# When the third block's x is loaded over the first block's in an eight-core time-mixing layer

**Profile.** How to read it: one execution, slowest core, us unless ns; L and a number is a source line. 1 busy time by engine, 2 the same in 40 slices (tenths; PEclk the granted TensorE clock), 3 DMA queues, 4 the chain that set the end, 5 groups by cost and what they waited for, 6 DMA issues and landing times.

```text
span 1084.6 us, 19391 instructions; the slowest of 8 cores (1062.2 to 1084.6 us)
## 1 busy us (share of the span) xinstructions
PE 1003.5 (93%) x6342; PEld 654.7 (60%) x6342; DVE 622.8 (57%) x967; ACT 425.2 (39%) x783; POOL 84.1 (8%) x170
## 2 busy tenths in 40 slices
PE   6979999999999999889989899999999999899960
PEld 3646566666666666546656565666666666566630
DVE  5977893111113333534978878144555557877988
ACT  4877782334331111012245668511111122665340
POOL 2100001000001011100012000000000000000000
PEclk8988888889999999989989899999999999999985
DMA  9831509979997989992599615799989742200114
GB/s 221 166 105 20 97 3 136 233 169 193 218 218 138 199 163 208 209 235 114 135 216 197 141 35 105 168 200 198 198 176 208 153 106 68 83 1 2 72 59 182
DMA packets 51794, 155.89 MB, mean 144 GB/s; under 512 B 5744, under 2 KB 17136, under 8 KB 51696
## 3 DMA queue, kind: packets, MB, share of 16 engines
q0 software_dynamic: 18144, 66.07, 36.7%
q1 hardware_dynamic: 29520, 68.86, 22.1%
q10 hardware_dynamic: 4032, 19.73, 5.5%
HBM read 195.40 MB, written 21.10 MB: 200 GB/s over the span
## 4 chain that ended last, share of the span: by engine, by line
PE 72%; DVE 8%; issue 7%; DMA 6%; ACT 5%; SPq 1%; DVEq 1%; ACTq 1%; POOL 0%; POOLq 0%
PE ps L578 70%; DMA wsl<-wt_o 3%; DMA zb<-xB 3%; ACT aT L646 2%; DVE X L878 1%; DVE x4b L878 1%; PE ps L522 1%; PE ps L517 1%; SPq L340 1%; DVE x4a L878 1%; DVE S L949 1%; DVE S L952 1%; ACT aT L717 0%; ACT L632 0%; ACTq L781 0%
## 5 line engine op out<-in xcount | busy, mean ns | idle before, releaser
L578 PE MATMUL ps<-M,wsl 128*128 128x342 bf16 (+1 forms) x2304 | 360.9, 323 | 9.7 <-POOL M L476 8.9
L578 PEld LDWEIGHTS ps<-M,wsl 128*128 128x128 bf16 x2304 | 234.4, 102 | 136.0 <-issue 11.5
L578 PE MATMUL ps<-mb,wsl 128*128 128x342 bf16 (+2 forms) x1536 | 236.5, 318 | 17.2 <-ACT Xh L682 7.0
L578 PE MATMUL ps<-Xh,wsl 128*128 128x342 bf16 (+1 forms) x1536 | 222.9, 308 | 0.0
L578 PEld LDWEIGHTS ps<-mb,wsl 128*128 128x128 bf16 x1536 | 152.7, 100 | 101.4 <-issue 21.1
L578 PEld LDWEIGHTS ps<-Xh,wsl 128*128 128x128 bf16 x1536 | 149.4, 97 | 73.4 <-issue 0.2
L908 DVE TENSOR_TENSOR tmp<-ps,s_t 128x342 f32<-128x342 f32 (+1 forms) x48 | 24.5, 511 | 198.0 <-PE ps L578 198.0
L578 PE MATMUL ps<-Xh,w 128*128 128x342 bf16 (+1 forms) x768 | 112.9, 310 | 0.0
L578 PEld LDWEIGHTS ps<-Xh,w 128*128 128x128 fp8e4 x768 | 75.6, 98 | 37.8 <-issue 1.2
L672 ACT ACTIVATE r_t<-ps 128x342 f32<-128x342 f32 (+1 forms) x48 | 21.9, 457 | 147.5 <-PE ps L578 147.5
L1025 DVE TENSOR_TENSOR tmp<-ps,r_t 128x342 f32<-128x342 f32 (+1 forms) x48 | 24.5, 510 | 93.8 <-PE ps L578 93.8
(11 more groups left out here) (110 smaller groups left out, 854.3 us busy)
## 6 DMA issues: line engine op xcount, KB each, us to landing
ffst<-wt_ffn SPq DMA_DIRECT2D x56, 512.0 KB, 7.4
wsl<-wt_r POOLq DMA_DIRECT2D x18, 512.0 KB, 7.4
wsl<-wt_k POOLq DMA_DIRECT2D x18, 512.0 KB, 9.3
wsl<-wt_v POOLq DMA_DIRECT2D x18, 512.0 KB, 9.7
x1s<-X ACTq DMA_DIRECT2D x12, 688.0 KB, 14.1
xp<-x1s SPq DMA_DIRECT2D x48, 172.0 KB, 7.0
wsl<-wt_o POOLq DMA_DIRECT2D x16, 512.0 KB, 22.7
wsl<-wt_ck POOLq DMA_DIRECT2D x16, 512.0 KB, 14.9
```

Of the source, the lines that this page charges most:

```text
L578: mm = e.matmul(bank(key)[:, lo:W], lhs[:, k, :], rhs, start=(k == 0), stop=(k == CH - 1))
```

**Old kernel.**

| | before |
|---|---|
| median of three runs | 1094.24 us |
| the profiled execution's own time | 1086.15 us |
| its span, slowest core (core 5) | 1084.6 us |
| TensorE matmul busy | 1003.5 us (93%) |
| VectorE / ScalarE / GpSimd busy | 622.8 / 425.2 / 84.1 us |
| chain that ended last | PE 72%, DVE 8%, issue 7%, DMA 6%, ACT 5% |
| of it the transfers zb<-xB | 3% |

**Task.**

```python
h = layernorm(x, ln1_g, ln1_b);  hp = shift(h)          # x: (4, 2048, 2048) f32; shift: by one token
xr, xk, xv = (mu * h + (1 - mu) * hp for mu in (mu_r, mu_k, mu_v))
r = sigmoid(xr @ Wr.T);  k = xk @ Wk.T;  v = xv @ Wv.T  # all W: 2048 x 2048
ek = exp(u + k);  wkv = ek * v / (ek + 1e-8)
x1 = x + (r * wkv) @ Wout.T
h2 = layernorm(x1, ln2_g, ln2_b)                        # mixed again with its shift: xr2, xk2
y = x1 + sigmoid(xr2 @ cWr.T) * (relu(xk2 @ cWk.T) ** 2 @ cWv.T)
x3 = layernorm(x + y)
out = layernorm(x3 + x3 @ ternary(W_ffn).T + bias)      # ternary: clip(round(W / mean|W|), -1, 1) * mean|W|
```

**Change tried.** The one wait for all 48 mixing steps of the first block goes. In its place each of the eight loads waits for the value mixing of the two slices that it overwrites: pair 0 for step 34, pair 1 for step 36, up to pair 7 for step 48. The wait for GpSimd's copy of two columns (`s_zs1`) stays.

```diff
         for n in range(3):
             if n == 2:
-                e.wait_ge(s_l1, 48)
                 e.wait_ge(s_zs1, 1)
             for g in range(8):
+                if n == 2:
+                    e.wait_ge(s_l1, 32 + 2 * g + 2)
                 e.dma_start(out=xz(n, 2 * g, 2), in_=xB[n, :, 2 * g:2 * g + 2, :]).then_inc(s_x[n][g], 16)
```

**Effect.** The edit saved 2.6% of the run time.

| | before | after |
|---|---|---|
| median of four | 1094.58 us (1087.9 to 1097.41) | 1067.09 us (1066.57 to 1212.21) |
| ratio after/before, 95% interval | | 0.9736 [0.9702, 0.977] |
| profiled execution's own time | 1086.15 us | 1066.57 us |
| its span, slowest core | 1084.6 us (core 5) | 1065.0 us (core 0) |
| TensorE matmul busy on that core | 1003.5 us | 974.4 us |

One thing is needed to read these numbers: in some executions one or more pairs of cores run for a stretch at a lower granted TensorE clock, as one die did in the profiled execution of before and one die in one of the four of after (1212.21 us); the clocks of the four timed executions of before are not on record.

What follows compares the result with a forecast made beforehand. The prediction took TensorE to set the pace from the third block's statistics on, with ScalarE waiting for it and no load late. Its terms summed to 0 us on the path: 1093 us, 8 times in 10 between 1085 and 1099 us.

Steps and rivals of the forecast that it cites:

- The third block's x is already on time: 0 us on the path: Third block's squares and statistics, from 75.25 and 78.10 us: neither waits for the loads, so earlier loads gain 0 us.
- The base: The kernel before as starting point: forecast 1093 us with no measurable change, its three runs lying 7 us apart.
- Contention, at most 1 us: Burst of loads, 68 to 78 us: no weights wanted before about 120 us share it, so at most 1 us gained.
- The way to slower: From 54 to 68 us, transfers beside ScalarE's passes: a tenth more on 13.05 us, some 1.3 us, about 1096 us.

**Why the prediction was wrong.**

The forecast was no measurable change, 1093 us (1085 to 1099); 1067.09 us was measured.

**The main cause.** The change shortens nothing. It makes it rare that a pair of cores (0 and 1, 2 and 3, 4 and 5, 6 and 7) falls to a granted clock of 0.81 at about 77 us and stays there until about 239 us, which adds some 20 us to the slowest core. Before, TensorE sat idle at half clock (0.50) while no transfers ran, and then the last three units of the first block and a burst of 2.8 MB started together at 69 us. Over many executions, 38 of 216 pairs of the kernel before had a lowered clock and a span of 1079 to 1089 us, which on all six cores whose trace shows that fall goes with it (1081 to 1085 us); with the change it was 0 of 64. By executions it is 29 of 54 against 0 of 16. Three other ways of breaking the coincidence did much the same: the burst put back beside the early transfers (1 of 48 pairs), TensorE kept busy through the idle stretch by 48 matmuls of no use, with the transfers left as before (0 of 56), and the burst moved 10 us later (0 of 48). The change's eight waits, each asking for the last mixing step so that the burst leaves where it did before, brought it back (8 of 28).

The fall near 77 us need not be all of the 27 us measured. The clocks of the four timed executions of before are not on record; 1087.9 us fits this fall alone, but 1094 to 1097 us is more than such pairs span, and points to falls elsewhere: one traced at about 129 us left its pair at 1090.1 us.

**"The third block's x is already on time: 0 us on the path"** was right, at equal clock. Cores in pairs that kept their clock span 1062.7 us before and 1062.5 us with the change (means of 294 and 120 spans), and the executions near the fastest of either kernel give a ratio of 0.999 [0.9946, 1.0035].

**The base was wrong.** The forecast took the 1094 us of before for the kernel's own time and the 7 us between its runs for its noise. The cores told otherwise: four at 1062 to 1067 us with a mean granted clock of 0.96, four at 1083 to 1085 us with 0.93 to 0.94, in one execution of one program. That the slowest core was 18 us longer than the other die's cores, at a lower clock, should have been a term of the sum: 13 of 54 executions of the kernel before, with every pair's clock kept, take 1067.8 us (median).

**"Contention, at most 1 us"** is the step that failed. The forecast saw the burst taken out of a stretch where the DMA engines are 0.86 busy, and asked only whose transfers share it. No transfer was late; the price was on TensorE's clock, for which the sum had no term: 0.81 granted for some 160 us, where it comes, and about 20 us on the core's span (1083.5 us for the slowed die of before, against 1062.7 us where the clock was kept).

**The way to slower**, transfers that slow ScalarE's passes over the same space, did not show: on core 0 ScalarE is busy 13.85 us from 54 to 68 us both without and with the transfers.

**What stays open.** What the chip reacts to, no run shows; shown is that the fall near 77 us all but goes when any one of three things goes: TensorE's restart from half clock, the transfers in that stretch, or their start from nothing at the same moment. This is no rule for other places: in one execution of the change a pair fell at about 535 us, after an idle stretch in which the DMA engines were 0.91 to 1.08 busy throughout. That the change also lowers the falls elsewhere (4 low pairs of 64, against 31 of 216 with other spans before) is not clear of chance, and with TensorE kept busy there were 13 of 56 of them.

**What to carry to other kernels.**

Before a time of an eight-core kernel is explained or forecast, read the span and the granted clock of every core; where one pair or die is longer at a lower clock, the kernel's own time is that of the others, and what brings the clock down is a term of its own. Look at what starts together after a stretch in which TensorE and the DMA engines are both idle: here it cost nothing to let the transfers begin in the idle stretch, and it took the median from 1086.7 to 1067.3 us on one chip; to let them begin after the restart cost 3.4 us, and still paid. Compare such kernels over many executions, by how often the clock is kept as well as by the time.

**What the runs showed of the hardware.**

- The lowered clock comes to pairs of cores: of 460 pairs 107 were low, and never one core of a pair alone. Of one die, cores 0 and 1 were at 0.81 while core 2 ran on at 1.00.
- In all four traces that have a low pair (one of the change among them, where cores 4 and 5 fell at about 535 us and span 1076.3 and 1078.5 us) the fall came 2 to 8 us after TensorE's return from half to full clock, as on core 5 of before (73 and 77 us), with the DMA engines 0.9 to 1.05 busy on average in between, and 0.81 lasted some 160 us (77 to 239, 129 to 290, 535 to 694 us). In one execution of the change four cores have a mean granted clock of 0.80 to 0.81 over spans of 1206 to 1211 us, so it can also last nearly the whole time.
- The Trainium skill, "TensorE: Matmul & The Clock Gate" (section "Seeing it yourself"), describes a peak-current limit that takes a whole die to 13/16 of 2.4 GHz. The size agrees with the 0.81 of the rows; "the whole die" does not, as a pair fell alone.
- 48 matmuls whose product is overwritten made the kernel faster at equal clock: cores that kept their clock span 1059.9 us against 1062.7 us, mostly, it seems, because the three units behind them took 7.12 us at full clock instead of 9 to 9.8 us.
